# Eight-core audio tower kernel: init split over two engines, deferred fold, one gelu load, last expert unit in two banks, new static order

## The chip, the cores and the metric

The kernel runs on the eight cores of one Trainium2 chip, one sequence per core, with no traffic between cores. The metric is device time in microseconds of the slowest core. A core has TensorE (PE; its weight loads are shown as PEld), VectorE (DVE), ScalarE (ACT), GpSimd (POOL) and SyncE (SP), each with its own instruction stream, tied together by semaphores.

## What is computed

Each core takes `x` of 750 tokens by 128 channels, in fp32, through three blocks:

```python
# token block
h = silu(conv1d(x, w_compress))                  # 128 -> 64
h = silu(conv1d(h, w_main, padding=1))           # 64 -> 64, 3 taps
y = layer_norm(conv1d(h, w_expand) + x)
y = layer_norm(gelu(y @ w_ff1.T) @ w_ff2.T + y)
x = max_over_3_tokens(y)                         # 748 tokens
# linear attention with decay, 8 heads of 16
q, k = (elu(q) + 1) / 4, elu(k) + 1
cum  = cumsum(log(0.9 + 0.1 * sigmoid(x @ decay_w.T + decay_b)))
out  = (q exp(cum)) . cumsum(k exp(-cum) v) / denominator
x    = x + rms_norm(out @ out_w.T) * norm_scale
# mixture of experts, 2 groups of 4 experts, 2 chosen in the better group
f = layer_norm(x)
y = x + swiglu(f @ shared_in.T) @ shared_out.T + sum_e p_e * (swiglu(f @ expert_in.T) @ expert_out[e].T)
```

## The kernel before

The tokens of a core are cut into two chunks, c = 0 and 1, of three tiles of 128 tokens each. Each chunk goes through the same forty steps (`STEPS`): compress, conv, ln1, y, ff1, ln2, z, pool, ln3, hn (the token block), v, qk, ktm, cum, then s0 to t2 (scores, attend, turn, for tiles 0 to 2), at, out, res (attention), f, gate, h0 to h3, shared, cnt, and e0 to e5 (experts). "y.1" below is step y of chunk 1.

Every engine runs a generator of these steps per chunk. The string `ORDERS[engine]` says by hand in which order the steps of the two chunks follow each other on that engine: `0` and `1` advance a chunk, `w` a third generator, `weights()`. On VectorE this third one rounds the expert weights to their high part (`w_hi`, L901, eight pieces), and before that makes rows of biases (`elu_biases`, `split_biases`); on GpSimd it makes the low part (`w_lo`, L306). An engine never leaves its order: if a step waits, all that stands behind it waits too.

TensorE also runs *fills*. `FILLS[c][name]` is the number of matmuls of 256 columns on the constant tile `busy` that `keep_busy` issues ahead of a step. Their results are read by nobody. They are issued always, and keep the activity of the engine up.

The steps that matter here:

- Start. VectorE clears and casts `busy` (L822, L824). TensorE waits for that, runs fourteen fills, then compress.0 (L409, L410). VectorE goes on with some thirty memsets, copies the q and k bias columns (`twice`, L857) and centres the identity (L860); six memsets of GpSimd (L294 to L299) run from the start. SP waits for the first two of these before it issues the bias rows and the big `wsplit` load.
- Fold. Two products and a transpose (`fold`, L360, L362) fold the centring into the weights `expand` and `ff2`. VectorE copies the result (L863). In conv.0 TensorE does this first, then the conv matmuls (L425, L427), then the residual (L387).
- Layer norms. ScalarE squares with row sums (L692), GpSimd takes the power -0.5 (L315), VectorE scales (L913), TensorE transposes (L376), VectorE applies gain and bias (y, L921; z, L928). The max over three tokens is L937 and L940.
- ScalarE's function tables are loaded by hand: gelu in conv.1 (L708), exp and log at the end of ln3 of both chunks (L725) and in gate (L777), silu in gate (L778).
- Scores. TensorE makes them (L530), VectorE masks them (L980). Step out: TensorE projects (L590), ScalarE squares (L767), VectorE scales (`o_scaled`, L1011). Step res on VectorE is L1018 to L1029, step f L1034, and TensorE's transposes of it are the first of f.
- Expert units e0 to e5: each is a tile by half of the experts, six matmuls of 512 columns (L669 to L671) into one PSUM bank. Even units are summed on VectorE (L1107, alternating between `held` and `acc`), odd ones on ScalarE and GpSimd (L811, L335 to L341). The last unit, e5.1, is summed on VectorE too, and L1114 adds `acc` to `held` before the store. ScalarE's copy of the transposed counts is L799.

Of the kernel before, what the change touches and what calls it, by code (L numbers as in the profile page):

```python
# [22 lines left out]
POOL = 3  # L23
# [34 lines left out]
def _layout():  # L58
# [44 lines left out]
    dict(compress=14, conv=3, ln1=3, ff1=3, ln2=3, z=18, hn=4, v=1, ktm=7, out=5, gate=1, cnt=3, e0=2, e1=5, e2=1, e3=1),  # L103
    dict(conv=2, ln1=3, ff1=4, ln2=12, z=3, pool=6, cum=1, s0=6, out=5, f=6, gate=6, h0=1, e4=1),
# [21 lines left out]
def build(nc, wpack, wsplit, brow, bexp, x, out):  # L126
    with ExitStack() as ctx:
# [94 lines left out]
        def tile(j):  # L222
            return slice(j * TILE, (j + 1) * TILE)
# [68 lines left out]
        def _(pool):  # L292
            TT = nc.gpsimd.tensor_tensor
            nc.gpsimd.memset(brow_s[:, :], 0.0).then_inc(padded, 1)  # L294
            nc.gpsimd.memset(bexp_s[:, :], 0.0).then_inc(padded, 1)
            nc.gpsimd.memset(elu_s[:, :], 0.0).then_inc(padded, 1)
            nc.gpsimd.memset(minus1[:, :], -1.0).then_inc(padded, 1)
            nc.gpsimd.memset(cnt9[0][:, :, :], 0.0).then_inc(padded, 1)
            nc.gpsimd.memset(cnt9[1][:, :, :], 0.0).then_inc(padded, 1)  # L299
# [48 lines left out]
        def _(pe):  # L348
# [20 lines left out]
            def steps(c):  # L369
# [60 lines left out]
                if c == 0:  # L430
                    residual(xs[c], c, 2)
# [223 lines left out]
                for n in range(2 * TILES):  # L655
# [9 lines left out]
                    dst = PS[:, B + half, :]  # L665
                    for hh in range(2):
                        cols = hh * EXP * D + half * BANK, hh * EXP * D + (half + 1) * BANK
                        hi, lo = h_hi[c][hh][:, tile(j)], h_lo[c][hh][:, tile(j)]
                        mm(dst, hi, part("expert_out", 0, *cols), start=hh == 0, stop=False)  # L669
                        mm(dst, hi, part("expert_out", 1, *cols), start=False, stop=False)  # L670
                        last = mm(dst, lo, part("expert_out", 0, *cols), start=False, stop=hh == 1)  # L671
                    last.then_inc(s["pe_exp"], 1)
                    yield f"e{n}"

            walk("PE", steps)


        @block.scalar
        def _(act):
# [5 lines left out]
            def steps(c):  # L685
# [39 lines left out]
                nc.scalar.preload_act_table_set("natural_log_exp_and_others")  # L725
# [94 lines left out]
        def _(dve):  # L820
# [387 lines left out]
```

## Time and profile before

| | us |
|---|---|
| median of three runs | 105.63 (105.59 to 105.86) |
| the profiled execution | 105.87 |
| its span, slowest core (5) | 103.7 |
| spans of the eight cores | 102.4 to 103.7 |
| PE, PEld busy | 95.3, 77.5 |
| DVE, ACT, POOL busy | 63.1, 47.2, 35.2 |

The span goes from the first to the last instruction of a core; the time is 2.2 us longer. Matmuls are pipelined and their ends are modelled, so that PE's busy share includes the drain of each run of matmuls. The chain of waits, followed back from the end, is 83% PE, 7% ACT and 7% DVE.

### The profile page before, as it was taken

Reading aid. Unit: us, or ns where it says so; the run is one execution under the profiler, and the core shown is the slowest. Engines: PE = TensorE matmul, PEld = TensorE weight load, DVE = VectorE, ACT = ScalarE, POOL = GpSimd, SP = SyncE. Lnnn points to the kernel's source line nnn. Section 1 sums busy time; section 2 is a strip of 40 time slices with the busy share of each in tenths; the row PEclk is TensorE's granted clock in tenths of the full one; section 3 lists DMA queues with packets and bytes.
Section 4 is the critical chain, followed back from the end, with each engine's and each line's share of the span. In section 5 each row is a group of like instructions: output and inputs, shape, how many; then the busy total and the mean of one; then the engine's idle time right before and its main releaser. Section 6 shows DMA issues by size and latency. Waiting matters only on the chain.

```text
span 103.7 us, 1850 instructions; the slowest of 8 cores (102.4 to 103.7 us)
## 1 busy us (share of the span) xinstructions
PE 95.3 (92%) x667; PEld 77.5 (75%) x667; DVE 63.1 (61%) x208; ACT 47.2 (46%) x138; POOL 35.2 (34%) x54
## 2 busy tenths in 40 slices
PE   1999998999979999999969899999999999999960
PEld 1946757978968864879934489999899998878730
DVE  5731049785226879488769953994774399270471
ACT  4023547704948356474230147474139954417400
POOL 7100020430630019303771211333213095706970
PEclk9999999999999999999999999999999999999999
DMA  2979910000000000000000000000000000000011
GB/s 45 263 180 298 303 57 9 0 0 0 0 0 3 6 0 0 0 0 0 6 0 0 0 0 6 0 0 0 0 3 0 0 6 25 0 25 0 0 50 47
DMA packets 1749, 3.46 MB, mean 33 GB/s; under 512 B 205, under 2 KB 1483, under 8 KB 1613
## 3 DMA queue, kind: packets, MB, share of 16 engines
q1 hardware_dynamic: 1597, 3.25, 12.0%
q10 hardware_dynamic: 144, 0.11, 0.3%
q8 instruction: 5, 0.08, 0.3%
q14 instruction: 3, 0.02, 0.1%
HBM read 2.97 MB, written 0.38 MB: 32 GB/s over the span
## 4 chain that ended last, share of the span: by engine, by line
PE 83%; ACT 7%; DVE 7%; issue 1%
PE PS L355 14%; PE PS L530 6%; PE PS L669 5%; PE PS L671 5%; PE PS L670 5%; PE PS L624 3%; PE PS L551 3%; PE PS L625 3%; PE PS L629 3%; PE PS L643 3%; PE PS L496 2%; PE PS L376 2%; PE PS L387 2%; PE PS L570 2%; PE PS L393 2%; PE PS L409 2%
## 5 line engine op out<-in xcount | busy, mean ns | idle before, releaser
L355 PE MATMUL PS<-busy 128*128 128x256 f32 x130 | 24.2, 317 | 2.2 <-DVE busy L824 2.2
L355 PEld LDWEIGHTS PS<-busy 128*128 128x128 f32 x130 | 19.2, 207 | 4.4 <-DVE busy L824 2.2
L315 POOL TENSOR_TENSOR rstd<-var,weights 128x3 f32<-128x3 f32 x6 | 5.3, 891 | 30.0 <-ACT squares L692 30.0
L306 POOL TENSOR_TENSOR w_lo<-split_staged,w_hi 128x384 fp32r<-128x384 f32 x8 | 8.0, 1007 | 7.0 <-DVE w_hi L901 7.0
L811 ACT ACTIVATE scores<-PS,comb 128x128 f32<-128x128 f32 x20 | 5.7, 370 | 8.9 <-PE PS L671 8.9
L913 DVE TENSOR_TENSOR normed<-PS,rstd 128x384 f32<-128x384 f32 x6 | 3.3, 556 | 10.4 <-POOL rstd L315 10.4
L669 PE MATMUL PS<-w_hi,h_hi 128*128 128x512 f32 x24 | 9.5, 396 | 0.0
L671 PE MATMUL PS<-w_hi,h_lo 128*128 128x512 f32 x24 | 9.5, 395 | 0.0
L670 PE MATMUL PS<-w_lo,h_hi 128*128 128x512 f32 x24 | 9.5, 394 | 0.0
L530 PE MATMUL PS<-q_own,k 64*128 64x512 f32 x24 | 8.2, 639 | 1.2 <-DVE scores L980 1.2
L1107 DVE SCALAR_TENSOR_TENSOR held<-PS,comb,held 128x128 f32<-128x128 f32 x14 | 4.9, 347 | 7.3 <-PE PS L671 7.3
L980 DVE TENSOR_TENSOR scores<-PS,weights 128x512 f32<-128x512 f32 x12 | 7.7, 683 | 0.9 <-PE PS L530 0.9
L692 ACT ACTIVATE squares<-PS 128x130 f32<-128x130 f32 x18 | 4.8, 274 | 4.1 <-PE PS L393 2.1
L759 ACT ACTIVATE num<-PS 128x256 f32<-128x256 f32 x6 | 2.3, 378 | 7.5 <-PE PS L551 7.5
L624 PE MATMUL PS<-f_hi,w_hi 128*128 128x384 f32 x16 | 5.6, 349 | 0.0
L335 POOL TENSOR_TENSOR scores<-scores 128x256 f32<-128x256 f32 x5 | 3.7, 738 | 5.0 <-ACT scores L811 5.0
L625 PE MATMUL PS<-f_hi,w_lo 128*128 128x384 f32 x16 | 5.4, 336 | 0.0
L671 PEld LDWEIGHTS PS<-w_hi,h_lo 128*128 128x128 f32 x24 | 4.5, 187 | 1.1
L530 PEld LDWEIGHTS PS<-q_own,k 64*128 64x128 f32 x24 | 2.8, 184 | 3.3 <-issue 2.6
L669 PEld LDWEIGHTS PS<-w_hi,h_hi 128*128 128x128 f32 x24 | 4.5, 188 | 1.0 <-ACT scores L811 0.2
L670 PEld LDWEIGHTS PS<-w_lo,h_hi 128*128 128x128 f32 x24 | 4.5, 188 | 0.8
L1107 DVE SCALAR_TENSOR_TENSOR acc_odd<-PS,comb,acc_odd 128x128 f32<-128x128 f32 x14 | 4.8, 343 | 0.0
(202 smaller groups left out, 222.8 us busy)
## 6 DMA issues: line engine op xcount, KB each, us to landing
split_staged<-wsplit SPq DMA_DIRECT2D x1, 1536.0 KB, 10.4
weights<-wpack SPq DMA_DIRECT2D x1, 705.0 KB, 8.1
out<-held SPq DMA_DIRECT2D x4, 64.0 KB
x<-x_cm SPq DMA_DIRECT2D x1, 192.5 KB, 3.0
x<-x_cm SPq DMA_DIRECT2D x1, 183.5 KB, 3.4
weights<-wpack SPq DMA_DIRECT2D x1, 161.0 KB, 3.4
weights<-wpack ACTq DMA_DIRECT2D x1, 104.0 KB, 3.2
out<-held SPq DMA_DIRECT2D x1, 63.0 KB
```

The costliest lines, as they stand in the source:

```text
L306: TT(w_lo[:, cols], staged[:, cols], w_hi[:, cols].bitcast(F32), ALU.subtract).then_inc(w_low, 1)
L315: TT(rstd[c][:, :], var[c][:, :], w("halfneg"), ALU.pow).then_inc(s["rstd_ready"], 1)
L355: mm(PS[:, CB * c + FREE_BANK[name], 0:BUSY], busy[:, 0:D], busy[:, :], start=True, stop=True)
L530: mm(PS[:, B + 2 + r, :].rearrange("p (a n) -> p a n", a=GH), k[c][rows, tile(j)], q_own[c][rows, :, tile(j)], start=True, stop=True, tile ...
L624: mm(dst, part(name, 0, lo, hi), f_hi[c][:, :], start=True, stop=False)
L625: mm(dst, part(name, 1, lo, hi), f_hi[c][:, :], start=False, stop=False)
L669: mm(dst, hi, part("expert_out", 0, *cols), start=hh == 0, stop=False)
L670: mm(dst, hi, part("expert_out", 1, *cols), start=False, stop=False)
L671: last = mm(dst, lo, part("expert_out", 0, *cols), start=False, stop=hh == 1)
L811: last = A(prod[c][k % 2][:, e, :], bank(c, 1, e * D, (e + 1) * D), ACT.Identity, scale=comb[c][:, j, 1, e:e + 1])
L980: V.tensor_tensor(sm[c][j % 2][:, b, :, :], src, causal, ALU.mult).then_inc(s["masked"], 1)
L1107: V.scalar_tensor_tensor(dst, src, comb[c][:, j, half, e:e + 1], dst, ALU.mult, ALU.add).then_inc(s["acc"], 1)
```

## The change

- GpSimd waits for `busy_ready` and then does its memsets, to which those of `h`, `vd`, `second` and `ones2_f` are added. The patches on `second` and `cnt9` move into `elu_biases`.
- TensorE gets a third generator with the fold, run behind conv.0. The residual of both chunks stands ahead of the conv matmuls. VectorE's copy of the fold, `elu_biases` and `split_biases` become steps of `weights()` of their own, eleven in all.
- The load of exp and log in ln3 is done for chunk 0 alone.
- e5.1 is split into two halves of 256 columns in two banks; `acc` is added to `held` before it, and its four sums all go to `held`, each after the one before.
- All four orders and both dictionaries of fills are new.

```diff
-    PE="00011000100110100010100100010110001010001111101010011001101000111101101110101111",
-    ACT="00011000110010100001000110010101000101011101100100101101011000110111111010110111",
-    DVE="1010000w010110w0010011000w010w10100100w010ww1w010110111011010100100110101111010111011101",
-    POOL="0010001001000w11111011101101ww101001ww0110w0100w0011w01001000100011011100001111011001111",
+    PE="00w101010010100100100010100100010110001010100111110010011001101000111101101110110111",
+    ACT="00101001010100010010001100100101010100101111001001110001010010111110110111010111",
+    DVE="010ww0010w101010ww0w00w1011000w010ww010111000w001110100111110001100100110111110110011100111",
+    POOL="0001101000000ww01w1110100w1101w00ww0000111101110001w101011010100010111100011110010110111",
...
-    dict(compress=14, conv=3, ln1=3, ff1=3, ln2=3, z=18, hn=4, v=1, ktm=7, out=5, gate=1, cnt=3, e0=2, e1=5, e2=1, e3=1),
-    dict(conv=2, ln1=3, ff1=4, ln2=12, z=3, pool=6, cum=1, s0=6, out=5, f=6, gate=6, h0=1, e4=1),
+    dict(compress=14, y=9, ln2=3, z=3, pool=2, ln3=2, hn=14, v=3, ktm=6, cum=2, s0=1, f=24, gate=4, h0=1, cnt=3, e0=1),
+    dict(y=18, ln2=1, pool=5, cum=1, out=4, f=11, gate=6, h0=1, e5=6),
...
+            MS = nc.gpsimd.memset
+            pool.wait_ge(busy_ready, 2)
+            MS(brow_s[:, :], 0.0).then_inc(padded, 1)
+            MS(bexp_s[:, :], 0.0).then_inc(padded, 1)
+            for c in range(2):
+                MS(h[c][:, POOLED[c]:WIDE], 0.0).then_inc(pads, 1)
+            for c in range(2):
+                MS(vd[c][:, :, :, HE:HP], 0.0).then_inc(pads, 1)
...
+            MS(second[:, :], -1.0).then_inc(b_split, 1)
+            MS(ones2_f[:, :], 1.0)
...
-            def fold():
-
+            def weights():
+
+                pe.wait_ge(w_next, 16)
+                pe.wait_ge(made, MADE)
...
+                yield "fold"
...
-                if c == 0:
-                    pe.wait_ge(w_next, 16)
-                    pe.wait_ge(made, MADE)
-                    fold()
+                pe.wait_ge(w_next, 16)
+                pe.wait_ge(made, MADE)
                 pe.wait_ge(pads, PADS)
-                if c:
-                    residual(xs[c], c, 2)
+                residual(xs[c], c, 2)
                 pe.wait_ge(s["h1_ready"], 2 - c)
...
-                if c == 0:
-                    residual(xs[c], c, 2)
...
+                    pieces = [(half, half * BANK, (half + 1) * BANK)]
+                    if last_unit(c, n):
+                        pieces = [(1, BANK, BANK + BANK // 2), (2, BANK + BANK // 2, 2 * BANK)]
...
-                nc.scalar.preload_act_table_set("natural_log_exp_and_others")
+                if c == 0:
+                    nc.scalar.preload_act_table_set("natural_log_exp_and_others")
...
             def weights():
+                dve.wait_ge(folded_pe, 1)
...
+                yield "folded"
                 elu_biases()
+                yield "elu rows"
                 split_biases()
+                yield "bias rows"
...
+                    if last_unit(c, n):
                         dve.wait_ge(s["acc"], done)
+                        V.tensor_tensor(held[c][:, j, :], held[c][:, j, :], acc[c][:, j, :], ALU.add).then_inc(s["acc"], 1)
+                        done += 1
+                        for e in range(EG):
+                            dve.wait_ge(s["pe_exp"], n + 1 + e // 2)
+                            dve.wait_ge(s["acc"], done)
+                            if e == EG - 1:
+                                dve.wait_ge(s["chunk_done"], TILES - 1)
+                            V.scalar_tensor_tensor(held[c][:, j, :], bank(c, 1 + e // 2, e % 2 * D, (e % 2 + 1) * D),
+                                                   comb[c][:, j, half, e:e + 1], held[c][:, j, :], ALU.mult,
+                                                   ALU.add).then_inc(s["chunk_done"] if e == EG - 1 else s["acc"], 1)
+                            done += 1
```

Written out, with fills as a number ahead of the step, TensorE's new order is: 14 compress.0, conv.0, fold, compress.1, ln1.0, conv.1, 9 y.0, ln1.1, ff1.0, 3 ln2.0, 18 y.1, 3 z.0, ff1.1, 2 pool.0, 2 ln3.0, 1 ln2.1, 14 hn.0, 3 v.0, qk.0, z.1, 6 ktm.0, 5 pool.1, 2 cum.0, 1 s0.0, ln3.1, s1.0, n0.0, s2.0, hn.1, n1.0, v.1, qk.1, t0.0, n2.0, t1.0, ktm.1, t2.0, 1 cum.1, at.0, s0.1, out.0, s1.1, n0.1, s2.1, n1.1, t0.1, 24 f.0, 4 gate.0, n2.1, 1 h0.0, h1.0, t1.1, t2.1, h2.0, h3.0, at.1, 4 out.1, shared.0, 3 cnt.0, 1 e0.0, e1.0, 11 f.1, 6 gate.1, 1 h0.1, h1.1, e2.0, h2.1, h3.1, e3.0, shared.1, cnt.1, e0.1, e4.0, e1.1, e2.1, e5.0, e3.1, e4.1, 6 e5.1. Before, the corresponding stretch from ln1.1 on was: 3 ln1.1, 18 z.0, pool.0, y.1, 4 ff1.1, ln3.0, 12 ln2.1, 4 hn.0, 1 v.0, qk.0, 3 z.1, 7 ktm.0, 6 pool.1, cum.0, s0.0; the steps from ln3.1 to at.0 stand as they stood; then 5 out.0, 6 s0.1, s1.1, n0.1, s2.1, n1.1, f.0, t0.1, 1 gate.0, n2.1, h0.0. On VectorE the order after at.0 was cum.1, out.0, s0.1, res.0, s1.1, n0.1, f.0, s2.1, and is now cum.1, s0.1, s1.1, out.0, n0.1, res.0, f.0, s2.1.

## Rows read from the trace of the kernel before

**Rows 1.** The page: costliest groups, busy us and mean ns; DMA issues, us to landing.

```profile
L355 PE MATMUL PS<-busy 128*128 128x256 f32 x130 | 24.2, 317 | 2.2 <-DVE busy L824 2.2
...
weights<-wpack ACTq DMA_DIRECT2D x1, 104.0 KB, 3.2
```

**Rows 2.** Busy time of each engine in a stretch: length, PE, PEld, DVE, ACT, POOL.

```profile
5.48:29.66 24.18, 22.86 (x166) 17.83 (x165) 10.85 (x37) 12.74 (x45) 4.95 (x6) 1.00 0.31 90
```

**Rows 3.** The chain of waits, in order of time: start us, us, what.

```profile
2.19 3.36 PE PS L355 x14
...
7.03 0.94 PE PS L355 x3
7.97 0.70 PE PS L360 x4
...
12.87 0.67 PE PS L387 x6
...
15.38 1.28 ACT L708
...
19.55 2.14 PE PS L355 x18
```

**Rows 4.** Instructions in order of time at the start, on POOL and DVE: start, us.

```profile
0.74 1.11 POOL L294 MEMSET brow_s<- 128x1218 f32 x1 [0.29 <-POOLq L1201]
...
1.17 0.97 DVE L824 CAST busy<-scores 128x256 fp32r<-128x256 f32 x1
...
16.16 0.30 DVE L875 CAST picked<-pick 128x256 fp32r<-128x256 f32 x1
```

**Rows 5.** Core 2 in order of time: the first conv matmuls.

```profile
7.57 0.55 PE L425 MATMUL PS<-conv_in,weights 128*64 128x192 f32 x4
```

**Rows 6.** Groups of instructions by line on ACT: busy us, mean ns, idle before.

```profile
L725 ACT ACT_TABLE_LOAD x2 | 2.6, 1283 | 0.0
```

**Rows 7.** In order of time, 16.8 to 29.6 us, on DVE and ACT.

```profile
16.82 0.17 DVE L885 TENSOR_SCALAR ties<-weights 128x16 f32<-128x16 f32 x1
...
19.40 0.35 DVE L892 SCALAR_TENSOR_TENSOR bexp_r<-bexp_h,second,bexp_s 128x128 fp32r<-128x128 f32 x1
...
22.06 0.68 DVE L928 TENSOR_SCALAR z<-PS,weights 128x384 f32<-128x384 f32 x1
...
22.77 0.68 DVE L921 TENSOR_SCALAR y<-PS,weights 128x384 f32<-128x384 f32 x1
...
23.37 0.55 DVE L937 TENSOR_TENSOR max<-z 128x382 f32<-128x382 f32 x1
...
27.04 1.28 ACT L725 ACT_TABLE_LOAD   x1
...
29.11 0.50 ACT L728 ACTIVATE n<-PS 128x384 f32<-128x384 f32 x1
```

**Rows 8.** In order of time around res.0 and f.0, on DVE and PE.

```profile
53.58 1.29 DVE L980 TENSOR_TENSOR scores<-PS,weights 128x512 f32<-128x512 f32 x2 [0.28 <-PE PS L530]
...
54.42 1.63 PE L530 MATMUL PS<-q_own,k 64*128 64x512 f32 x4 [0.87 <-DVE scores L980]
...
57.98 0.85 DVE L1034 TENSOR_SCALAR f_normed<-held,f_mv,f_rstd 128x128 f32<-128x128 f32 x3
...
59.97 0.55 PE L376 MATMUL PS<-weights,f_normed 128*128 128x128 f32 x3
```

**Rows 9.** ACT in order of time at cnt.1 and e3.0.

```profile
87.14 0.49 ACT L799 ACTIVATE counts_cm<-PS 128x384 fp32r<-128x384 f32 x1 [1.53 <-PE PS L639]
87.53 1.14 ACT L811 ACTIVATE scores<-PS,comb 128x128 f32<-128x128 f32 x4
```

**Rows 10.** DVE in order of time at the end of the span.

```profile
98.74 0.35 DVE L1107 SCALAR_TENSOR_TENSOR held<-PS,comb,held 128x128 f32<-128x128 f32 x1 [1.79 <-PE PS L671]
...
100.14 0.35 DVE L1107 SCALAR_TENSOR_TENSOR held<-PS,comb,held 128x128 f32<-128x128 f32 x1 [0.28 <-PE PS L671]
...
101.30 0.29 DVE L1114 TENSOR_TENSOR held<-held,acc_odd 128x128 f32<-128x128 f32 x1
```

More of the change, by code:

```diff
@@ L293, in _ @@
             TT = nc.gpsimd.tensor_tensor
[L294 to L299, printed above, removed]
+            MS = nc.gpsimd.memset
[6 more added lines that the diff above has]
+                MS(vd[c][:, :, :, HE:HP], 0.0).then_inc(pads, 1)
+            MS(elu_s[:, :], 0.0).then_inc(padded, 1)
+            MS(minus1[:, :], -1.0).then_inc(padded, 1)
+            MS(second[:, :], -1.0).then_inc(b_split, 1)
+            MS(ones2_f[:, :], 1.0)
+            MS(cnt9[0][:, :, :], 0.0).then_inc(padded, 1)
+            MS(cnt9[1][:, :, :], 0.0).then_inc(padded, 1)
             pool.wait_ge(made, MADE - 2)
@@ L664, in steps @@
                         pe.wait_ge(s["prod_ready"], act_products(c, n - 2))
[L665 to L672, printed above, removed]
+                    pieces = [(half, half * BANK, (half + 1) * BANK)]
+                    if last_unit(c, n):
+                        pieces = [(1, BANK, BANK + BANK // 2), (2, BANK + BANK // 2, 2 * BANK)]
+                    for b, lo_col, hi_col in pieces:
+                        dst = PS[:, B + b, 0:hi_col - lo_col]
+                        for hh in range(2):
+                            cols = hh * EXP * D + lo_col, hh * EXP * D + hi_col
+                            hi, lo = h_hi[c][hh][:, tile(j)], h_lo[c][hh][:, tile(j)]
+                            mm(dst, hi, part("expert_out", 0, *cols), start=hh == 0, stop=False)
+                            mm(dst, hi, part("expert_out", 1, *cols), start=False, stop=False)
+                            last = mm(dst, lo, part("expert_out", 0, *cols), start=False, stop=hh == 1)
+                        last.then_inc(s["pe_exp"], 1)
                     yield f"e{n}"
-            walk("PE", steps)
+            walk("PE", steps, weights)
         @block.scalar
@@ L837, in _ @@
             MS(xs[1][:, FRONT[1] + 1:WIDE + 1], 0.0).then_inc(pads, 1)
+            MS(h2[1][0:HALF, FRONT[1]:WIDE], 0.0).then_inc(pads, 1)
             for c in range(2):
@@ L840, in _ @@
                 MS(g[c][HALF:HALF + 1, :], 1.0).then_inc(pads, 1)
-                MS(h[c][:, POOLED[c]:WIDE], 0.0).then_inc(pads, 1)
-                MS(vd[c][:, :, :, HE:HP], 0.0).then_inc(pads, 1)
-            MS(h2[1][0:HALF, FRONT[1]:WIDE], 0.0).then_inc(pads, 1)
-            V.memset(second[:, :], -1.0).then_inc(b_split, 1)
-            V.memset(ones2_f[:, :], 1.0)
-            dve.wait_ge(b_split, 1)
-            dve.wait_ge(padded, 6)
-            V.memset(second[0:EXP + 1, 0:1], 0.0)
-            V.memset(second[0:1, 1:2], 0.0)
-            for n in range(2):
-                one = n * (EXP + 1) + EXP
-                for c in range(2):
-                    last = V.memset(cnt9[c][:, :, one:one + 1], 1.0)
-            last.then_inc(b_split, 1)
             dve.wait_ge(w_first, 16)
@@ L860, in _ @@
             V.tensor_scalar(w("center", 0, D), w("ident"), 1.0 / D, None, ALU.subtract).then_inc(made, 1)
-            dve.wait_ge(folded_pe, 1)
-            lo = WCOLS["expand"][0]
-            V.tensor_copy(W[0:HALF + 1, lo:lo + 2 * NC1].rearrange("p (a n) -> p a n", a=2)[:, :, 0:D],
-                          PS[0:HALF + 1, BANKS - 1, 0:2 * D].rearrange("p (a n) -> p a n", a=2)).then_inc(folded, 1)
             def elu_biases():
                 dve.wait_ge(padded, 6)
+                dve.wait_ge(b_split, 1)
+                MS(second[0:EXP + 1, 0:1], 0.0)
+                MS(second[0:1, 1:2], 0.0)
+                for n in range(2):
+                    one = n * (EXP + 1) + EXP
+                    for c in range(2):
+                        last = MS(cnt9[c][:, :, one:one + 1], 1.0)
+                last.then_inc(b_split, 1)
                 V.tensor_scalar_add(elu_s[0:4, :], PS[0:4, BANKS - 1, 2 * D:3 * D], 1.0).then_inc(padded, 1)
@@ L1099, in steps @@
                     j, half = n // 2, n % 2
-                    if on_dve(c, n):
+                    if on_dve(c, n) and not last_unit(c, n):
                         dve.wait_ge(s["pe_exp"], n + 1)
                         for e in range(EG):
-                            src = PS[:, CB * c + half, e * D:(e + 1) * D]
                             dst = (held, acc)[e % 2][c][:, j, :]
```

16 lines of the change are left out of this document (9 added, 7 removed).

## The prediction

> **What bounds the kernel now.** I read the page's costliest groups first, then the core's stretches one by one, the chain of waits from start to end, and the instructions in order of time around each edit. Everything below is core 5, the slowest.
>
> TensorE is the bound, but in two ways. Its costliest group is not work: 130 fill matmuls, written by `keep_busy` [rows 1], which always run, whether or not anybody waits. Eighteen of them take 2.14 us in the chain, 0.119 us each; the first fourteen take 3.36 us, 0.24 each, because the clock is still at its low level (1.2 GHz) [rows 3]. So fills are time that TensorE spends instead of standing. By FILLS, 56 of them stand in the front, 5.48 to 29.66 us. There TensorE is busy for 22.86 of 24.18 us, so 1.3 us are shown idle [rows 2]; since the modelled end of a matmul lies some 0.2 us behind its issue, each wait hides that much more. My estimate, from the starts of all matmuls against the usual distance of their kind, is 1.9 us of real waiting there and 4.3 us in the whole span. From 68.7 us on it hardly ever waits. A new order is therefore worth what it takes out of waits and fills in the first two thirds, and nothing more.
>
> **The ceiling.** The new FILLS hold 92 + 53 = 145 against 74 + 56 = 130: 15 x 0.119 = 1.8 us more of unconditional work. All else on TensorE is the same except the last unit. Thus gain <= start (0.67, below) + all waits (4.3) + tail (0.7) - 1.8 = 3.9 us, with no wait left anywhere. The walk below has to stay clearly under that.
>
> **The change part by part.**
>
> *Init split.* VectorE's cast of `busy` (L824) takes 0.97 us; a cast of the same 128x256 later takes 0.30. The long one started at 1.17, and GpSimd's memset of `brow_s` ran from 0.74 to 1.85; 1.85 + 0.30 = 2.15 is where the cast ended [rows 4]. Now GpSimd waits on `busy_ready` before its first memset, so the cast should end at 1.47 and the fills start at 1.52 for 2.19: 0.67 gained if the inputs are there when the fourteen fills end at 4.8: the first weights land 3.2 us after their issue at 0.73 [rows 1], x at most 3.4 us after 0.74, so they are. Bounds: 0, if the cast is long for a reason of its own, to 0.67; I take 0.67, as the arithmetic closes. What moves to GpSimd (h, vd, second, ones2_f, about 1.2 us) has until 6 us for `pads`; `brow_s` is 0.8 later, so SP's bias-row and `wsplit` issues are 0.3 later, and their first readers come at 15 and 22 us. Hidden.
> The Trainium skill, "SBUF — State Buffer", "Who interferes with whom", says that GpSimd and a VectorE copy or cast in its two-port mode exclude each other for a whole instruction; the trace agrees (1.85 + 0.30). The same rule speaks against the change: `twice` and the centring `tensor_scalar` may now stand behind a GpSimd memset, by up to 1.11 us. That would not alter the sum, as the centring is needed only at 6.3.
>
> *Fold out of the way.* Between compress.0 and conv.0 lie three fills and the fold, 0.94 + 0.70 + about 0.1 = 1.7 us; now six residual passes lie there, 0.67 at the full clock, 1.34 at the low one [rows 3]. That gives 0.4, so conv.0 starts at 7.6 for 8.7. But the residual no longer fills the wait behind conv.0; fold (0.7) and compress.1 (0.76) do, and ln1.0 starts at 10.05 for 10.79: 0.74 gained in all, y.0 the same. The low clock matters here: core 2, whose clock rose early, had conv.0 at 7.57 [rows 5], 1.1 us ahead of core 5, and its span is 1.3 shorter.
> A rule of the Trainium skill, "TensorE: Matmul & The Clock Gate", Part 1, is that the clock's look at activity runs freely and does not begin with the kernel. By it the rise might stay where it is instead of moving 0.67 earlier, and 0.67 us more work at half rate would cost 0.3: 103.8 in place of the 103.5 below.
>
> *Gelu table.* On ScalarE conv_out.1 now comes earlier against ff1.0, so that the load at 15.38 [rows 3], which made ff1.0 wait until 16.68, should lie at 13.5 to 14.7, under y.0. ff1.0 starts at 15.6, and ln2.0 at 16.6 for 17.58: 1.0. The second load at L725 [rows 6] goes too; it lay at 38.8, where ScalarE was done 0.1 before its next input. Worth 0.
>
> *Bias rows.* `split_biases` takes 16.82 to 19.75 on VectorE [rows 7]; now it follows y.0, about 15.0 to 17.9. The squares of ln1.1 and ln2.0 end at 17.5 and 18.6, GpSimd's two powers at 18.45 and 19.6, so it stays hidden; were it 0.5 us later it would cost that.
>
> *Order in the front.* Today z.0 (22.06) is followed by y.1 (0.68) before the max at 23.37 [rows 7]. Now y.1 stands ahead: y.1 20.25, z.0 20.95, max 21.66, h ready 22.8 for 24.5: gain 1.7. ln3.0 22.95, table load 25.2 to 26.5, hn.0 after fourteen fills at 26.4. On ScalarE n3 no longer stands behind ln2.1's squares (load 27.04, n3 29.11 [rows 7]): n3 at 27.0, v.0 at 27.6 for 29.66. **Gain at v.0: 2.06.** TensorE's account agrees: start 0.67, two fills fewer 0.2, and 1.2 of the 1.9 us of waits.
>
> *Middle.* ln2.1's squares now run after n3 and its power behind three `w_lo` pieces of GpSimd (1.0 each), so norm.1 ends at 30.3, where VectorE would have begun q at 30.1, and z.1 waits for it: minus 0.25, two fills fewer give nearly that back, s0.0 33.65 for 35.49. Until at.0 the orders are the same: **gain 1.85 at at.0.**
>
> *s0.1 to at.1.* This is where it should lose. All times of this paragraph are on the old clock, with the 1.85 left out. s0.1 moves ahead of out.0, and VectorE takes four score masks (53.58, 1.29 for two [rows 8]) before `o_scaled`. out.0 is done at 52.15, its squares at 53.2, but VectorE has masks until 54.5; `o_scaled` to 55.05, a state, then res.0 1.9: 57.3 for 56.66. f's norm starts at 58.3 for 57.98. TensorE goes s2.1, n1.1, t0.1 without the waits of today (1.45 and 0.42), then 24 fills, 2.9 us, until 60.25; f.0 starts there, for 59.97 [rows 8]. Minus 0.28. h0.0 is 0.4 late, n2.1's copy ahead of the silu of h1.0 gives that back at h2.0, and at.1's transposes, after `at`, start 0.03 late. Bounds: 0.3 earlier (fills would end with the norm) to 1.0 later. **Gain 1.8 at at.1.**
>
> *at.1 to the end.* TensorE never waits here, so the fills tell: two fewer to f.1, plus 0.24. From there three fewer (0.36), but ScalarE now drains e3.0 (1.14) before it copies the counts (0.49) [rows 9], and cnt.1 stands until 88.27 on the old clock, 0.05 late in place of early; then one fill ahead of e4.1 less: plus 0.1.
>
> *Last unit.* In the trace VectorE starts on e4.1 at 98.74, on e5.1 at 100.14, and ends at 101.59 [rows 10]. Four sums in a row pitch at 0.26; those that depend on each other pay 0.35 + 0.02. New: e4.1's sums 98.74 to 99.87, merge to 100.18, then 4 x 0.37 = 101.66. TensorE: six fills 0.72 and 1.43 of half matmuls end at 100.85, and two sums at 101.6. Either way nothing is gained over today's 101.59, though without the fills the saving looks like 0.7. Bounds -0.2 to 0.4; I take 0.
>
> **Sum:** 1.8 + 0.24 + 0.1 = 2.1 us. The profiled execution's span of 103.7 becomes 101.5. Its time was 105.87, 2.2 around the span and 0.24 above the median of 105.63; the same 2.1 off the median is **103.5 us**.
>
> **Rivals.**
> 1. *More of it comes through* (chance 0.12). The res chain isn't delayed (0.28), z.1 doesn't wait (0.25) and the counts copy is in time (0.25): 102.7. Against it: VectorE's order is written out, and the masks stand there.
> 2. *The fills swallow part* (0.23). Long runs of fills (18, 14, 24) stand where the chain behind them may be ready earlier than they end. If f.0's 24 cost 1.0 and the start gives 0 or the residual's slow passes push conv.0, 104.2 to 105.2: 104.7. For it: they cannot be skipped, and 15 are new.
> 3. *No change* (0.05). All edits under the waits of others: 105.6. It needs f's chain and the front both to give nothing.
> 4. *Slower* (0.10), by one mechanism: a stretch at the low clock that isn't there today. At the start it costs some 3 us (fourteen fills 1.7, compress 0.7, three fills 0.6 [rows 3]). A second one of the same length, where conv.1 and y.0 now have fewer fills around them or TensorE stands for norm.1 at z.1, gives 105.63 - 2.1 + 3.0 = 106.5. It decides from 4.2 us of work at half rate on. Against it: the wait between the score matmuls before 54.42 (1.45 us between starts, 0.87 shown [rows 8]) has no fall behind it, and my longest new one is 0.6.
>
> **How the numbers follow.** The forecast, 102.9 to 104.2, has 0.50. The range for 8 in 10 takes in rival 1 and most of rival 2: 102.3 to 105.3. A measurement of this kernel can't tell less than 0.3%, 0.3 us. Faster by more: 0.50 + 0.12 + 0.23 = 0.85; within: 0.05; slower: 0.10.
>
> **What the new profile would show.** Cast of `busy` at 0.30 us and the first fill at 1.5 (else the start is wrong); conv.0 at 7.6 and the gelu load ended before ff1.0 needs it; z.0 and pool with no y.1 between, v.0 at 27.6; f.0 after the end of f's norm by about 1 us, preceded by 24 fills; L650 of the second half preceded by a wait for the counts copy; the last VectorE sums starting before TensorE's last matmul ends. Wrong would be: conv.0 at its old time, norm.1 far behind qk.0, or matmuls of double length after 10 us.

## The result, and the profile after

| | before | after |
|---|---|---|
| median, us | 105.61 (105.35 to 105.86, 4 runs) | 104.05 (103.74 to 104.34, 4 runs) |
| ratio | | 0.9845, 95% interval 0.9815 to 0.9876 |
| the profiled execution, its span | 105.87, 103.7 (core 5) | 104.12, 102.3 (core 6) |
| spans of the cores | 102.4 to 103.7 | 101.3 to 102.3 |
| PE, DVE, ACT, POOL busy | 95.3, 63.1, 47.2, 35.2 | 96.6, 62.4, 46.1, 35.9 |

The change gains 1.56 us by the medians, 1.75 by the two profiled executions and 1.3 by their spans (103.65 and 102.35 before rounding). The forecast was 2.1 us, 103.5. Measured a second time, the changed kernel gave 103.93. Executions in which a die or single cores lie far behind the others are left out of all ratios and ranges below.

First the page of the changed kernel: busy time, the chain by engine, the costliest group. All rows of the changed kernel are of core 6, its slowest.

```profile
PE 96.6 (94%) x688; PEld 79.2 (77%) x688; DVE 62.4 (61%) x202; ACT 46.1 (45%) x137; POOL 35.9 (35%) x60
...
PE 88%; DVE 6%; ACT 1%; issue 1%; DVEq 0%
...
L367 PE MATMUL PS<-busy 128*128 128x256 f32 x145 | 24.5, 307 | 1.5 <-DVE busy L839 1.5
```

TensorE is the chain even more than before, 88% for 83%. The fills are 145 for 130 [rows 1], as FILLS says. The front, from compress.0 to v.0, shows where waits went; the row answers to [rows 2].

```profile
4.88:27.09 22.21, 21.99 (x163) 17.35 (x163) 11.02 (x32) 11.98 (x40) 5.25 (x6) 1.00 0.37 102
```

In the front PE is idle for 0.22 us where it was 1.32, and the stretch is 1.97 shorter. (The row starts 0.08 behind the first matmul of compress.0, at 4.80; that of before starts with it. From first matmul to v.0 it is 22.29 for 24.18, 1.89 shorter.) With the 0.67 at the start this is the gain. Now the instructions in order of time, start of the span (answers to [rows 3] and [rows 4]), GpSimd, VectorE, TensorE, ScalarE:

```profile
1.52 1.11 POOL L300 MEMSET brow_s<- 128x1218 f32 x1 [1.07 <-DVE busy L839]
...
1.17 0.29 DVE L839 CAST busy<-scores 128x256 fp32r<-128x256 f32 x1
...
1.52 3.36 PE L367 MATMUL PS<-busy 128*128 128x256 f32 x14 [1.52 <-DVE busy L839]
...
7.54 0.55 PE L437 MATMUL PS<-conv_in,weights 128*64 128x192 f32 x4
...
13.39 1.28 ACT L722 ACT_TABLE_LOAD   x1
...
15.45 0.84 ACT L729 ACTIVATE ff_hidden<-PS,weights 64x192 f32<-64x192 f32 x2 [0.78 <-PE PS L458]
```

The cast takes 0.29, fills start 0.67 earlier, and the gelu load is done at 14.67, before ff1.0 has its input. The end of the front (answers to [rows 7]), VectorE, then ScalarE:

```profile
19.80 0.68 DVE L934 TENSOR_SCALAR y<-PS,weights 128x384 f32<-128x384 f32 x1
20.49 0.68 DVE L941 TENSOR_SCALAR z<-PS,weights 128x384 f32<-128x384 f32 x1
21.20 0.56 DVE L950 TENSOR_TENSOR max<-z 128x382 f32<-128x382 f32 x1
...
26.55 0.49 ACT L743 ACTIVATE n<-PS 128x384 f32<-128x384 f32 x1 [0.48 <-PE PS L391]
```

The max begins at 21.20 for 23.37, n3 at 26.55 for 29.11, and TensorE's v.0 at 27.09 for 29.66. So 2.57 us are gained at v.0. The next rows answer to [rows 8], VectorE ahead, then TensorE:

```profile
51.17 1.29 DVE L993 TENSOR_TENSOR scores<-PS,weights 128x512 f32<-128x512 f32 x2 [0.81 <-PE PS L540]
...
56.15 0.86 DVE L1047 TENSOR_SCALAR f_normed<-held,f_mv,f_rstd 128x128 f32<-128x128 f32 x3 [0.96 <-POOL f_rstd L334]
...
55.27 3.12 PE L367 MATMUL PS<-busy 128*128 128x256 f32 x24
58.23 0.49 PE L391 MATMUL PS<-weights,f_normed 128*128 128x128 f32 x3
```

The norm of f ends at 57.01, and f.0 starts 1.22 later, behind 24 fills. There the gain is 1.74. The end of the chain of waits (answers to [rows 10]):

```profile
97.94 0.63 DVE held L1124
...
98.67 0.36 DVE held L1131
99.03 0.03 issue
99.06 0.02 DVEq L1128
99.08 0.04 issue
99.12 0.36 DVE held L1131
...
100.02 0.35 DVE held L1131
```

e4.1's sums start at 96.78 for 98.74, 1.96 earlier; the last sum ends at 100.37 for 101.59, only 1.22 earlier. So 0.74 was given back in the last unit.

Laid out along the span, forecast and measurement are:

| gain at | forecast | measured |
|---|---|---|
| first fill | 0.67 | 0.67 |
| conv.0 | 1.1 | 1.16 |
| ln2.0 | 1.0 | 1.12 |
| max.0 | 1.7 | 2.17 |
| v.0 | 2.06 | 2.57 |
| at.0 | 1.85 | 2.28 |
| f.0 | 1.57 | 1.74 |
| at.1 | 1.8 | 1.69 |
| e4.1's first sum | 2.14 | 1.96 |
| end of VectorE | 2.1 | 1.22 |

The table compares the slowest core of either kernel, and these differ in their clock. By the medians over the eight cores conv.0 goes from 7.96 to 7.18, 0.78 earlier in place of 1.16.

### The profile page after: what moved, and what is told of

Same layout as the page of the kernel before. It is cut to its first block, busy times and chain, and to the rows that moved or that the text cites. A ratio compares the mean times of both kernels' runs of the same rounds, so it can differ in the third digit from the quotient of the medians.

```text
span 102.3 us, 1894 instructions; the slowest of 8 cores (101.3 to 102.3 us)
## 1 busy us (share of the span) xinstructions
PE 96.6 (94%) x688; PEld 79.2 (77%) x688; DVE 62.4 (61%) x202; ACT 46.1 (45%) x137; POOL 35.9 (35%) x60
## 4 chain that ended last, share of the span: by engine, by line
PE 88%; DVE 6%; ACT 1%; issue 1%; DVEq 0%
PE PS L367 17%; PE PS L540 7%; PE PS L683 5%; PE PS L685 5%; PE PS L684 5%; PE PS L402 4%; PE PS L561 3%; PE PS L634 3%; PE PS L635 3%; PE PS L639 3%; PE PS L391 3%; PE PS L653 3%; PE PS L580 2%; PE PS L424 2%; PE PS L408 2%; PE PS L555 2%
## 5 line engine op out<-in xcount | busy, mean ns | idle before, releaser
L367 PEld LDWEIGHTS PS<-busy 128*128 128x128 f32 x145 | 20.5, 203 | 2.2 <-DVE busy L839 1.5
L683 PE MATMUL PS<-w_hi,h_hi 128*128 128x512 f32 (+1 forms) x26 | 9.9, 379 | 0.0
L684 PE MATMUL PS<-w_lo,h_hi 128*128 128x512 f32 (+1 forms) x26 | 9.8, 377 | 0.0
L685 PE MATMUL PS<-w_hi,h_lo 128*128 128x512 f32 (+1 forms) x26 | 9.8, 377 | 0.0
L1119 DVE SCALAR_TENSOR_TENSOR held<-PS,comb,held 128x128 f32<-128x128 f32 x12 | 4.1, 345 | 7.0 <-PE PS L685 6.9
L540 PE MATMUL PS<-q_own,k 64*128 64x512 f32 x24 | 7.6, 641 | 0.0
L337 POOL TENSOR_TENSOR f_lo<-f,f_hi 128x384 fp32r<-128x384 f32 x2 | 2.0, 1002 | 7.1 <-DVE f_hi L1062 7.1
L341 POOL TENSOR_TENSOR h_lo<-q_exp,h_hi 128x384 fp32r<-128x384 f32 x2 | 2.0, 1008 | 6.4 <-ACT h_hi L802 6.4
```

What stands on the lines that cost most here:

```text
L367: mm(PS[:, CB * c + FREE_BANK[name], 0:BUSY], busy[:, 0:D], busy[:, :], start=True, stop=True)
L540: mm(PS[:, B + 2 + r, :].rearrange("p (a n) -> p a n", a=GH), k[c][rows, tile(j)], q_own[c][rows, :, tile(j)], start=True, stop=True, tile ...
```

## The experiments

Times are medians in us, with the lowest and highest behind them; a ratio is against the kernel before, measured beside it, with its 95% interval. Each edit is made in the changed kernel unless it says otherwise.

**The changed kernel again** (the base of comparison).

> The changed kernel once more, as the mark for the three beside it. Both theories: 1.4 to 1.7 us under the kernel before, as first measured (104.05 against 105.61).

103.93 (103.9 to 104.28), ratio 0.9852 [0.9817, 0.9886]. In this profile the merge L1124 took 0.29 instead of 0.62, so the 0.62 of the first profile is no property of the code.

**Fifteen fills ahead of f.0.**

```diff
-    dict(compress=14, ..., s0=1, f=24, gate=4, ...),
+    dict(compress=14, ..., s0=1, f=15, gate=4, ...),
```

> Fifteen fills ahead of f.0 in place of 24, nothing else. Theory (fills overrun): in the changed kernel f's norm ends on VectorE at 57.01 us, while the 24 fills hold TensorE until 58.1, and from there to the end TensorE hardly waits; nine fills of 0.119 us less give 1.05 us, all of it at the end: 0.9 to 1.1 us under the changed kernel, f.0 at 57.1. Rival (another wait takes over): the masks of s2.1, which end at 58.2, or ScalarE's table load hold n2.1 and h0.0 where they are; then 0 to 0.4 us.

102.67 (102.63 to 103.0), ratio 0.9732 [0.9698, 0.9766]: 1.26 less than the changed kernel measured beside it. TensorE and VectorE now meet:

```profile
55.12 2.03 PE L367 MATMUL PS<-busy 128*128 128x256 f32 x15
56.98 0.49 PE L391 MATMUL PS<-weights,f_normed 128*128 128x128 f32 x3
...
55.99 0.86 DVE L1047 TENSOR_SCALAR f_normed<-held,f_mv,f_rstd 128x128 f32<-128x128 f32 x3 [0.96 <-POOL f_rstd L334]
```

The norm ends at 56.85 and f.0 starts at 56.98, 1.25 earlier. Nine fills at 0.12 are 1.1 us, and all of it reached the end; the other 0.15 this core had ahead already, as its fills begin at 55.12 for 55.27. The norm ends only these 0.16 earlier, so the rest of f's lateness is VectorE's.

**The last unit: old form, and new form, both with no fills ahead of it.**

```diff
-    dict(y=18, ..., h0=1, e5=6),
+    dict(y=18, ..., h0=1),
```

and, in the first of the two alone, the one bank, the alternating sums and the merge behind them as in the kernel before.

> The last expert unit as in the kernel before (one bank, sums alternating between two tiles, one merge after them), and the six fills ahead of it left out. Theory (the new tail is bound by VectorE's chain of dependent sums): TensorE then ends its last unit at about 98.1 us in place of 98.8, VectorE sums and merges in 1.45 us as before, and the store is released at 99.55 in place of 100.37: 0.7 to 0.9 us under the changed kernel. Rival (the split in two banks is what saves): without it the end comes as late or later, 0 to 0.4 us over the changed kernel.

> The changed kernel without the six fills ahead of the last expert unit. Theory (VectorE's chain of the sums of e4.1, the merge and four dependent sums sets the end): TensorE ends 0.7 us earlier and nothing else moves, 0 to 0.1 us gained. Rival (TensorE and its fills set the end): 0.6 to 0.7 us gained.

Old form 103.77 (103.45 to 103.85), ratio 0.9824 [0.9789, 0.9858]; new form 103.97 (103.84 to 104.11), ratio 0.9853 [0.9815, 0.989]. The new form without fills is as fast as with six: TensorE and its fills do not set the end, VectorE's chain does. But the old form gained only 0.16, where 0.7 to 0.9 was expected. That expectation missed. The old form's tail, VectorE, GpSimd, SP's issues of the four last stores, and the same issues of the new form:

```profile
99.21 0.34 DVE L1117 SCALAR_TENSOR_TENSOR acc_odd<-PS,comb,acc_odd 128x128 f32<-128x128 f32 x1
99.61 0.29 DVE L1123 TENSOR_TENSOR held<-held,acc_odd 128x128 f32<-128x128 f32 x1
...
99.06 0.45 POOL L353 TENSOR_TENSOR held<-held,scores 128x128 f32<-128x128 f32 x1
...
97.49 2.88 SPq L291 DMA_DIRECT2D out<-held  x4
```

```profile
97.39 3.04 SPq L291 DMA_DIRECT2D out<-held  x4
```

The merge waits also for `chunk_done`, that is for the other tile's last add, GpSimd's in e3.1. That ends at 99.51 and VectorE's own last sum at 99.55, so here GpSimd is level with the sums and does not hold the merge; but it would hold it if the sums were faster, as the run with alternating sums below shows. Part of the miss is the expectation's base: it took 100.37, with the long merge of the first profile, as the new form's end, and in the second profile that end is 100.13. From cnt.1's matmul on the counts (L660 in the changed kernel) to VectorE's end the old form takes 13.42 us and the new 13.70, so only 0.3 could be gained, and about 0.15 of that is given back behind VectorE. Most of this is SP's: its issue of the last store ends 0.47 behind VectorE's end at 99.90 in the old form and 0.34 behind the 100.09 of the new. The last issue itself takes 0.43 where it follows right behind that of e3.1's store (99.54 to 99.87, then 99.93 to 100.36), and 0.32 where there is a gap between them (99.57 to 99.90, then 100.12 to 100.44).

**GpSimd from the start.** The wait ahead of GpSimd's memsets goes.

```diff
-            pool.wait_ge(busy_ready, 2)
             MS(brow_s[:, :], 0.0).then_inc(padded, 1)
```

> The changed kernel without GpSimd's wait on busy_ready, so that its memsets run from the start as before. Theory (the cast of busy stands behind GpSimd's first memset): the cast takes 0.97 us again, the first fill starts at 2.19 in place of 1.52, and the end comes 0.6 to 0.7 us later than in the changed kernel. Rival (the inputs, or the point where the clock rises, set the start of the real work): 0 to 0.3 us later.

104.68 (104.61 to 104.81), ratio 0.9909 [0.9884, 0.9934]: 0.6 to 0.75 more. The long cast is back, GpSimd then VectorE:

```profile
0.74 1.11 POOL L299 MEMSET brow_s<- 128x1218 f32 x1 [0.29 <-POOLq L1219]
...
1.17 0.97 DVE L838 CAST busy<-scores 128x256 fp32r<-128x256 f32 x1
```

**The kernel before with the wait alone.**

```diff
             TT = nc.gpsimd.tensor_tensor
+            pool.wait_ge(busy_ready, 2)
             nc.gpsimd.memset(brow_s[:, :], 0.0).then_inc(padded, 1)
```

> The kernel before with one line added: GpSimd waits on busy_ready ahead of its first memset. Theory: cast 0.3 us, first fill at 1.52, 0.6 to 0.7 us under the kernel before. Rival: 0 to 0.3 us under it, as the clock rises where it rises.

105.05 (104.94 to 105.18), ratio 0.9943 [0.9921, 0.9965]: 0.6 to 0.7 less than before, by one line. The two runs, one with the wait taken away and one with the wait alone, agree on the size of the init split. On this kernel's eight cores conv.0 starts at 7.48 in the median, against 7.96 before and 7.18 in the changed kernel. So at conv.0 the wait alone gives 0.48, and the 0.3 left is the most that fold and residual can have given there.

**z.0 ahead of y.1 on VectorE again.** In VectorE's order string z.0 stands ahead of y.1; no other engine changes.

```diff
-  DVE: ... y.1, z.0, pool.0 ...
+  DVE: ... z.0, y.1, pool.0 ...
```

> The changed kernel with z.0 ahead of y.1 on VectorE, as before the change; all else stays. Theory (y.1 between z.0 and the max is what the new order takes out of the front, and the fills behind it can't give it back): ff1.1, the max and n3 come 0.7 us later, and so does the end: 0.6 to 0.8 us over the changed kernel. Rival (the fourteen fills ahead of hn.0 and the table load set n3 anyway): 0 to 0.3 us.

105.35 (105.14 to 105.47), ratio 0.9965 [0.9953, 0.9976]: 1.3 us more, twice what was expected for y.1's 0.68. The direction was right and the mechanism was another. VectorE, then TensorE:

```profile
20.68 0.68 DVE L941 TENSOR_SCALAR z<-PS,weights 128x384 f32<-128x384 f32 x1 [0.74 <-PE PS L391]
21.28 0.67 DVE L934 TENSOR_SCALAR y<-PS,weights 128x384 f32<-128x384 f32 x1
21.86 0.55 DVE L950 TENSOR_TENSOR max<-z 128x382 f32<-128x382 f32 x1
...
22.00 0.55 PE L458 MATMUL PS<-y,weights 128*64 128x192 f32 x4 [1.36 <-DVE y L934]
```

This core began 0.18 later (conv.0 at 7.72 for 7.54); with that off, the max is only 0.48 later than in the changed kernel, but ff1.1, which reads y.1, is 1.28 later (22.00 for 20.54), and ln3.0 and fourteen fills stand behind ff1.1 on TensorE. n3 is 1.2 later. Here VectorE stands idle from 19.94 to 20.68 for z.0's transposes; in the changed kernel y.1's 0.68 fills that gap.

**The residual of chunk 0 behind its conv.** The residual alone goes back to where it was; the fold stays out of the way.

```diff
-                residual(xs[c], c, 2)
+                if c:
+                    residual(xs[c], c, 2)
                 pe.wait_ge(s["h1_ready"], 2 - c)
...
                 last.then_inc(s["pe_conv"], 1)
+                if c == 0:
+                    residual(xs[c], c, 2)
```

> The changed kernel with the residual of chunk 0 behind the conv matmuls again, the fold still behind conv.0. Theory of the forecast (residual ahead of conv fills the wait for ScalarE, at half rate where the clock is low): conv.0 starts earlier by up to 0.1 on a core with a late clock, ScalarE's silu sets it at 7.4; but 0.7 us of residual stand between conv.0 and the fold, ln1.0 comes at 10.6 in place of 9.9: 0.4 to 0.7 us over the changed kernel. Rival (slow passes ahead of conv cost as much as they cover): 0 to 0.2 us either way.

Two of the ten executions are comparable, 104.71 and 106.18; ratio 0.9982 [0.9927, 1.0037]. As a time this is inconclusive. The other eight took 107.5 to 110.6, the median of all ten is 107.64. The profile says more: on core 2, whose conv.0 starts at 7.35, n3 comes at 27.08, where core 7 of the changed kernel has 7.31 and 26.32. So the move costs 0.7 behind conv.0, since six passes now stand ahead of the fold and compress.1 while nothing fills TensorE ahead of conv.0. Core 3 of the same execution:

```profile
7.83 0.91 PE L438 MATMUL PS<-conv_in,weights 128*64 128x192 f32 x4 [1.12 <-ACT conv_in L718]
...
9.50 1.67 PE L402 MATMUL PS<-weights,x 128*128 128x130 f32 x6
...
14.58 0.83 PE L402 MATMUL PS<-weights,x 128*128 128x130 f32 x6
15.35 0.54 PE L438 MATMUL PS<-conv_in,weights 128*64 128x192 f32 x4
```

The conv matmuls of chunk 0 take 0.91 and those of chunk 1 0.54; six residual passes take 1.67 and 0.83. The core's records have the clock at its low level (1.2 GHz) until 14.08 us, and its span is 106.0, against 101.9 to 102.8 of the others. Between 6 and 8 us its TensorE was busy for 0.88 us, at the low level; core 6 of the changed kernel, also not yet risen at 6, was busy for 2.00 and rose at 7.11. But cores 0, 5 and 6 of core 3's own execution were busy for the same 0.88 us between 6 and 8 and rose at 6.5 to 6.9, so these rows do not say what sets core 3 apart. It is rival 4's mechanism, a stretch at the low clock, in an experiment and not in the change.

The spans show how often it may have happened. Of the 80 cores of the ten executions 18 took 104.3 us or more, in steps (104.3 to 104.4, 105.7 to 106.0, 108.8), in nine executions of the ten; the others stayed at 103.0 or less. Of the kernel before and of the two runs on GpSimd's wait, 27 executions measured beside it, no core took more than 103.6; the ten of z.0 ahead of y.1 had two late cores of 80, at 109.5 and 109.7. So late cores come far more often with this edit, and the residual ahead of conv.0 may protect the rise; but the late rise itself is seen on one core of one profile, and that it is the cause in the other executions isn't shown.

**The second load of exp and log back.**

```diff
-                if c == 0:
-                    nc.scalar.preload_act_table_set("natural_log_exp_and_others")
+                nc.scalar.preload_act_table_set("natural_log_exp_and_others")
```

> The changed kernel with the load of exp and log at the end of ln3 put back for chunk 1 too. One edit. Theory (the load was hidden, as ScalarE has slack between ln3.1 and n3.1): 103.9 to 104.2, no change from the changed kernel, 1.28 us more of ScalarE and nothing on the path. Rival (a load in that place stands on the path to hn.1 and v.1, because n3 of chunk 1 stands right behind it): up to 1.3 us more, 104.7 to 105.4.

104.18 (104.03 to 104.19), ratio 0.9851 [0.9837, 0.9866], the changed kernel's own ratio. Its ScalarE:

```profile
36.53 1.28 ACT L739 ACT_TABLE_LOAD   x1
37.91 0.38 ACT L773 ACTIVATE num<-PS 128x256 f32<-128x256 f32 x1
```

In the changed kernel ScalarE is idle for 1.39 us ahead of that `num`. The load fills the gap with 0.1 to spare.

**Fifteen fills, and alternating sums in the two-bank tail.**

```diff
-                            V.scalar_tensor_tensor(held[c][:, j, :], bank(c, 1 + e // 2, ...), ..., held[c][:, j, :], ...)
+                            dst = (held, acc)[e % 2][c][:, j, :]
+                            V.scalar_tensor_tensor(dst, bank(c, 1 + e // 2, ...), ..., dst, ...)
```

with the merge behind them, 15 fills ahead of f.0 and none ahead of e5.1.

> The changed kernel with 15 fills in place of 24 ahead of f.0, no fills ahead of e5.1, and the four sums of the last unit alternating between held and acc again, with the merge behind them, while the unit stays in two banks. Against the run with 15 fills alone (102.67). The dependent sums pitch at 0.425, independent ones at 0.26 in the records. Theory (the chain of VectorE sets the end): before the store now stand merge 0.3 to 0.6 and 4 x 0.425 = 2.0 to 2.3; then 0.26, a wait for the second bank if any, 2 to 3 x 0.26, merge 0.35 behind them, with TensorE's last matmuls the bound: 0.2 to 0.5 less, 102.2 to 102.5. Rival (store and TensorE hide it, as the two runs without these fills showed hardly anything): 102.6 to 102.7.

102.84 (102.7 to 102.95), ratio 0.9731 [0.9718, 0.9743]: the ratio of the fifteen fills alone. By the ratio the rival was right, and the trace names what hides the gain, VectorE then GpSimd:

```profile
97.59 0.34 DVE L1127 SCALAR_TENSOR_TENSOR acc_odd<-PS,comb,acc_odd 128x128 f32<-128x128 f32 x1
98.45 0.29 DVE L1133 TENSOR_TENSOR held<-held,acc_odd 128x128 f32<-128x128 f32 x1 [0.52 <-POOL held L353]
...
97.90 0.45 POOL L353 TENSOR_TENSOR held<-held,scores 128x128 f32<-128x128 f32 x1
```

The sums end at 97.93 and the merge waits 0.52 for GpSimd's last add of e3.1, at 98.35. The tail has three bounds within half a microsecond: TensorE, VectorE's sums, and GpSimd's e3.1. Behind them comes SP, whose last issue again takes 0.44 right behind that of e3.1's store.

**The masks behind the chain of f**, and 11 fills. The masks of s1.1 go behind out.0, and the state of n0.1 behind res.0.

```diff
-  DVE: cum.1, s0.1, s1.1, out.0, n0.1, res.0, f.0, s2.1
+  DVE: cum.1, s0.1, out.0, s1.1, res.0, n0.1, f.0, s2.1
```

> The changed kernel with VectorE's order after s0.1 changed from s1.1, out.0, n0.1, res.0, f.0 to out.0, s1.1, res.0, n0.1, f.0, and 11 fills in place of 24 ahead of f.0. Against the run with 15 fills alone (102.67), where the norm ends 0.13 us before f.0's first matmul, so that norm and fills end together. Theory (the masks of s1.1 and the state of n0.1, which stand ahead of o_scaled and res.0, hold the norm up; with them behind, it ends about 0.5 us earlier, and four fills fewer let TensorE follow): 102.2 to 102.4. Rival A (the norm moves but the masks, 0.55 later, stop TensorE between the scores of s1.1 and s2.1 for as long): 102.6 to 102.8. Rival B (the masks become the path: attend and turn of chunk 1 late, TensorE stands): 103.0 or more.

103.84 (103.76 to 104.03), ratio 0.9826 [0.9813, 0.984]. Rival B: 1.2 us worse than the fifteen fills. The norm did end 0.5 earlier (on core 5 56.33 for 56.85, conv.0 at 7.44 and 7.38). Core 2, TensorE then VectorE:

```profile
55.12 0.47 PE L555 MATMUL PS<-vd,k_tm 128*128 128x136 f32 x2 [0.97 <-DVE state L1000]
...
58.19 0.49 PE L391 MATMUL PS<-weights,f_normed 128*128 128x128 f32 x3
...
54.68 0.30 DVE L1000 TENSOR_TENSOR state<-PS,weights 128x136 f32<-128x136 f32 x1
55.73 0.86 DVE L1047 TENSOR_SCALAR f_normed<-held,f_mv,f_rstd 128x128 f32<-128x128 f32 x3 [0.75 <-POOL f_rstd L334]
```

TensorE stands 0.97 us for the state of n0.1, and only then goes through n1.1, t0.1 and the fills to f.0, 1.6 us behind the norm. What f gained, its neighbours ahead of it in TensorE's order lost twice over. So the change's order is right to put masks and state first; it pays for that with the later norm.

**The version that the records point to**: 15 fills ahead of f.0, 16 in place of 18 ahead of y.1, none ahead of e5.1, the last unit as before.

```diff
-    dict(compress=14, ..., f=24, ...),
-    dict(y=18, ..., h0=1, e5=6),
+    dict(compress=14, ..., f=15, ...),
+    dict(y=16, ..., h0=1),
```

> The best version the records point to: the changed kernel with 15 fills in place of 24 ahead of f.0, 16 in place of 18 ahead of y.1, no fills ahead of e5.1, and the last unit as in the kernel before. Against the run with 15 fills alone (102.67, ratio 0.973). Theory: ahead of y.1 the norm ends at 18.94 and the first transpose starts at 19.28, so two fills too many; with 16, y.1 starts 0.24 earlier, the norm of z.0 ends at 19.76 for transposes that today start at 19.96, so z.0, the max and all behind it gain 0.15 to 0.2. The old last unit without fills ended at GpSimd's last add of e3.1 and was worth 0.1 to 0.16. Together 0.25 to 0.35: 102.3 to 102.45, ratio 0.969 to 0.971. Rival A (z.0's norm or ScalarE's n3 behind its table load holds the front, so only the tail counts): 102.5 to 102.6. Rival B (two fills fewer let the clock fall, or the long runs of fills are needed): 103.5 or more.

102.63 (102.43 to 102.83), ratio 0.971 [0.9689, 0.9732]. The best of all by the ratio, 0.2 us under the fifteen fills alone, though the intervals overlap; the time lies above the 102.3 to 102.45 that was expected, and the gain isn't told from none. VectorE's norm of z.0, then TensorE's transposes of it:

```profile
19.45 0.56 DVE L924 TENSOR_TENSOR normed<-PS,rstd 128x384 f32<-128x384 f32 x1 [0.26 <-POOL rstd L327]
...
20.07 0.55 PE L391 MATMUL PS<-weights,normed 128*128 128x128 f32 x3
```

The two fills at y.1 gave 0.1 at v.0 and not 0.15 to 0.2 (conv.0 to v.0 19.47 for 19.55): y.1's transposes start right at their norm, but z.0's (20.07) now start right at theirs (20.01), so the norm holds the front.

The fold behind conv.0, ScalarE's order with the gelu load, and the order of the middle have no run of their own; what is said of them is read from the profiles.

## Why the prediction came out as it did

The sign, the range and the likeliest case (102.9 to 104.2) held; the forecast was 0.55 too low. Its steps miss by up to 0.5 on the one side and 0.7 on the other. That they came out this close together is in part luck: the front gave 0.5 more than forecast, and all behind it 1.4 less.

- **Init split, 0.67:** right, by the cast at 0.29 and by two runs, one with the wait taken away and one with it alone. The cast was long for the memset beside it: 0.97 us with it, 0.29 without. `twice` and the centring, which might have stood behind a memset, cost nothing: they end at 4.73, before compress.0 starts at 4.80. The Trainium skill, "SBUF — State Buffer", "Who interferes with whom", has GpSimd and a VectorE cast in its two-port mode exclude each other for a whole instruction, and the trace agrees.
- **The clock's rise.** The records have the rise to 2.4 GHz between 4.73 and 7.45 us on the eight cores of the changed kernel, all of which had run the same fills from 1.5 on. The median of eight cores differs from profile to profile (5.65 to 6.83 with fills from 1.52 on), so all kept profiles are taken: 95 cores with fills from 1.5 on rise at 6.06 in the mean (4.37 to 7.64, the one at 14.08 left out), 16 with fills from 2.05 or 2.19 on at 6.82 (5.53 to 8.38). So as a whole the rise moved with the start. The 0.3 us of a rise that stays in place did not occur, as the two runs on the wait gave 0.6 to 0.7 at the end. The spread within one execution agrees with the Trainium skill, "TensorE: Matmul & The Clock Gate", Part 1, that the look at activity runs freely and does not begin with the kernel. The sum by it, 103.8, was nearer to the result only because of the tail.
- **Fold, gelu, order in the front, 2.06 at v.0:** the mechanism was right and the size too small, 2.57. ln2.0 gained 1.12 for 1.0. The order gained 1.05 between ln2.0 and max.0 for 0.7, as y.1 starts at 19.80 and not at 20.25, and all behind it with it. The prediction's cross-check has two fills fewer in the front; by FILLS it is one, 55 for 56, and the forecast did not hang on it. The run with z.0 first shows also that the prediction named only half of what this step does: y.1 early lets ff1.1 go, and it is ff1.1 that the rest stands behind.
- **Second load at nothing:** right, with 0.1 to spare.
- **Middle, minus 0.2:** measured minus 0.29 (2.57 to 2.28). z.1 did wait for its norm, 0.18 us in the trace, until 29.87.
- **s0.1 to f.0, minus 0.28:** the step was mis-sized, minus 0.54. The chain of the norm was forecast 0.3 later on the old clock and is 0.45. The account of TensorE was 0.26 short, as it let TensorE run s2.1, n1.1 and t0.1 without any wait. The prediction named the 24 fills as what f.0 stands behind, and took that as a small matter, 0.28 net. Taking nine of them away gives 1.26. So the first half of rival 2's condition, that the 24 fills cost 1.0, held; it was a gain left unused rather than a loss against before.
- **f.0 to at.1, plus 0.23** (1.57 to 1.8): measured minus 0.05, the third largest miss. h0.0 came late as forecast, 1.58 ahead of before where f.0 was 1.74. But the prediction let n2.1's earlier copy give that back at h2.0, and h2.0 is 1.69 ahead (64.86 for 66.55): 0.11 given back for 0.4. From h0.0 to h2.0 the trace shows no wait of TensorE in either kernel, so there was no more to get.
- **at.1 to e4.1, plus 0.34:** measured plus 0.27. Up to f.1 it is 0.10 for 0.24, as the fill taken away ahead of out.1 came back as a wait of 0.19 for ScalarE's `at_cm`. The counts copy ends at 86.30 and the matmul that reads it starts at 86.35, so TensorE hardly stood for it.
- **Last unit, 0:** this is the step that failed, a chain of dependent sums that was sized too short. Measured minus 0.74 in the profiled execution and minus 0.40 in the second one, both outside the bounds of -0.2 to 0.4. The forecast had 2.92 us from e4.1's first sum to the end, 0.07 more than before, and the first profile has 3.59. Of the 0.67 between them the four sums are 0.22: they pitch at 0.45 (the chain: 0.36 and 0.09 of issue and queue) and take 1.70 in all, not four times 0.37, which came from the 0.02 of issue that the chain of before shows ahead of the merge. Another 0.11 is the same step between merge and first sum, taken as nothing. The last 0.33 is the merge at 0.62; it was 0.29 in the next profile (below).
- **The rest:** the profiled pair was 1.75 apart and the medians are 1.56; core 5 of before had the latest rise of its kernel (8.38 us; its conv.0 at 8.70, core 2's at 7.57 [rows 5]), and so flattered the gain.

By the rivals: up to at.0 0.4 more than forecast came through, but it came in the front and not by rival 1's terms. The chain of res was delayed, by 0.45 where 0.3 was forecast, and z.1 waited; only the counts copy was all but in time. The fills of rival 2 took the surplus at f.0. Neither rival held the tail, which ate the rest.

## What to carry over

Fills are unconditional work, so count them so that they end with what they wait for. Look in the trace for the end of the producer and the first real matmul behind the fills; a distance of over 0.15 us is a gain for the taking (here 1.2 us at f.0 by one number). A step moved in a written-out order is to be costed by all its readers, on each engine that stands in order behind one of them, as y.1 by way of ff1.1 and the masks by way of n0.1 show. At the end of a kernel, list every engine that must be done, not the latest alone, and the queue that issues the stores as well: shortening one bound here gave 0.0 to 0.16 of the 0.3 to 0.7 it seemed to hold.

## What was not expected of the hardware

- One core's clock rose at 14.08 us (the residual behind its conv), where the other seven of the same execution had 4.4 to 6.9, and cost 3.2 us of span against the next.
- A sum on VectorE that waits for the one before it, with a semaphore wait of its own ahead, pitches at 0.45 us, against 0.26 for sums that alternate between two targets: 0.19 us per link.
- Two adds of fp32, one on VectorE and one on GpSimd, started 0.01 us apart, and one of them came out long. The changed kernel's first profile, then its second:

```profile
97.94 0.62 DVE L1124 TENSOR_TENSOR held<-held,acc_odd 128x128 f32<-128x128 f32 x1
97.95 0.46 POOL L349 TENSOR_TENSOR held<-held,acc_odd 128x128 f32<-128x128 f32 x1
```

```profile
98.03 0.29 DVE L1124 TENSOR_TENSOR held<-held,acc_odd 128x128 f32<-128x128 f32 x1
98.04 0.61 POOL L349 TENSOR_TENSOR held<-held,acc_odd 128x128 f32<-128x128 f32 x1
```

  In the first VectorE's add is 0.33 longer, in the second GpSimd's 0.15. In two more profiles of the same tail (the new form without fills, and the fifteen fills) GpSimd's takes 0.58 and 0.60 and VectorE's 0.29; where the two do not overlap they take 0.45 and 0.29. It looks like exclusion in which either may lose; it was not tested by itself.
- SP's issue of a store took 0.43 or 0.44 us right behind another (0.06 between them) and 0.32 with 0.2 or more between them, in the last stores of all eight profiles that were compared.
